# Four-layer PixArt kernel: self-attention scores in 64-row halves, one stack eviction, a tail in parts and a new order

**Profile.** How to read it: one execution, slowest core, us unless ns; L and a number is a source line. 1 busy time by engine, 2 the same in 40 slices (tenths; PEclk the granted TensorE clock), 3 DMA queues, 4 the chain that set the end, 5 groups by cost and what they waited for, 6 DMA issues and landing times.

```text
span 317.3 us, 8312 instructions; the slowest of 8 cores (313.4 to 317.3 us)
## 1 busy us (share of the span) xinstructions
PE 286.1 (90%) x3034; PEld 188.7 (59%) x3034; DVE 214.0 (67%) x862; ACT 201.0 (63%) x554; POOL 89.2 (28%) x140
## 2 busy tenths in 40 slices
PE   8599989999999979999999999598889999878776
PEld 3258546555666657777666766265569767534432
DVE  5846989589870246456789895979969979433231
ACT  5370575868689867977958964367735266526353
POOL 5000046520230054007274461666641100000110
PEclk9976899999999999999999999879999999999999
DMA  6799000000000000000000000000000000000000
GB/s 154 247 311 342 10 2 3 3 3 2 1 5 4 2 0 2 3 2 2 3 2 2 4 0 3 0 3 1 2 0 3 2 0 2 4 0 0 2 1 8
DMA packets 3032, 9.05 MB, mean 29 GB/s; under 512 B 739, under 2 KB 1968, under 8 KB 2608
## 3 DMA queue, kind: packets, MB, share of 16 engines
q1 hardware_dynamic: 2760, 8.48, 8.7%
q10 hardware_dynamic: 232, 0.05, 0.1%
HBM read 8.41 MB, written 0.07 MB: 27 GB/s over the span
## 4 chain that ended last, share of the span: by engine, by line
PE 51%; DVE 25%; ACT 11%; POOL 6%; issue 5%; DMA 1%; DVEq 0%; ACTq 0%; POOLq 0%
PE bank L1444 12%; DVE mmax L1359 4%; PE outputs L1741 4%; PE bank L1688 3%; PE bank L1557 3%; PE bank L1496 3%; PE bank L1597 3%; PE bank L1636 3%; PE bank L1460 3%; ACT PQ_others L1104 2%; DVE left L1384 2%; ACT L989 2%; POOL xhat L910 2%; POOL rstd L905 2%; PE bank L1582 2%
## 5 line engine op out<-in xcount | busy, mean ns | idle before, releaser
L1460 PE MATMUL bank<-spread_out 128*128 128x512 bf16 (+11 forms) x214 | 53.6, 328 | 3.9 <-ACT PQ_others L1104 1.4
L905 POOL TENSOR_TENSOR rstd<-veps,half_neg 128x1 f32<-128x1 f32 x27 | 15.1, 560 | 137.1 <-DVE veps L1172 137.0
L1359 DVE TENSOR_REDUCE mmax<-bank 128x1 f32<-128x512 f32 x64 | 40.9, 682 | 10.8 <-PE bank L1557 10.6
L1005 ACT ACTIVATE PT<-bank 128x512 f32<-128x512 f32 x64 | 34.8, 601 | 8.8 <-PE bank L1688 8.6
L1104 ACT ACTIVATE PQ_others<-bank,shift 128x77 f32<-128x77 f32 (+1 forms) x144 | 33.4, 335 | 8.1 <-DVE shift L1387 5.5
L1104 ACT ACTIVATE PQ<-bank,shift 128x77 f32<-128x77 f32 (+2 forms) x96 | 29.4, 407 | 10.6 <-DVE shift L1366 9.3
L1366 DVE TENSOR_REDUCE shift<-bank 128x4 f32<-128x308 f32 (+2 forms) x56 | 27.1, 515 | 10.7 <-PE bank L1597 8.5
L1460 PEld LDWEIGHTS bank<-spread_out 128*128 128x128 bf16 x214 | 20.5, 103 | 21.6 <-issue 3.2
L1262 DVE COPY PT<-bank 77x512 f32<-77x512 f32 (+2 forms) x32 | 21.7, 681 | 12.6 <-PE bank L1444 11.9
L1007 ACT ACTIVATE PT<-bank 77x512 f32<-77x512 f32 (+2 forms) x40 | 23.2, 596 | 5.3 <-PE bank L1444 4.8
L1444 PE MATMUL bank<-ident,PQ_others 128*77 128x128 f32 (+1 forms) x144 | 22.0, 279 | 3.0 <-POOL PQ_others L922 2.4
(11 more groups left out here) (163 smaller groups left out, 598.7 us busy)
## 6 DMA issues: line engine op xcount, KB each, us to landing
W<-in_w SPq DMA_DIRECT2D x1, 1920.0 KB, 26.2
ada_then_heads<-in_ada SPq DMA_DIRECT2D x1, 1664.0 KB, 10.3
Wg<-in_raw SPq DMA_DIRECT2D x1, 1088.0 KB, 19.0
rows<-in_row SPq DMA_DIRECT2D x1, 896.0 KB, 16.5
context_then_hidden<-in_wc SPq DMA_DIRECT2D x1, 512.0 KB, 13.4
rope<-in_rope SPq DMA_DIRECT2D x1, 512.0 KB, 20.2
vrows<-in_vrow SPq DMA_DIRECT2D x1, 448.0 KB, 12.1
W<-in_w SPq DMA_DIRECT2D x1, 384.0 KB, 19.8
```

What stands on the lines that cost most here:

```text
L905: pool.tensor_tensor(rstd[:, b, 0:n], veps[:, b, 0:n], half_neg[:, 0:n], ALU.pow)\
L1005: act.activation(to, frm, ACT.Exp, scale=SCALE).then_inc(ready_by_scalar.sem, 1)
L1359: dve.tensor_reduce(mmax[:, b, t, h:h + 1], src[:, :], AX, ALU.max).then_inc(empty, 1)
L1460: pe.matmul(to[:, 0:n], operands[:, 0:P], operands[:, 0:n], start=True, stop=True)
```

**Starting point.**

- time, median of 3 (lowest): 319.17 us (318.24)
- the profiled execution: 319.13 us, span 317.3 us on core 7, cores 313.4 to 317.3
- mean granted clock of TensorE: 0.972 to 0.983
- busy, of the span: PE 286.1 us (90%), DVE 214.0 (67%), ACT 201.0 (63%), POOL 89.2 (28%)
- chain that ended last: PE 51%, DVE 25%, ACT 11%, POOL 6%, issue 5%
- matmuls that only keep TensorE busy (line 1460): 214, 53.6 us busy

**Task.**

```python
q, k, v = heads(modulate(ln(x)) @ W_qkv + b_qkv)         # 16 heads of 8
attn = softmax(einsum('bqhd,bkhd->bhqk', q, k) / sqrt(8))  # 512 keys
x = x + gate * (einsum('bhqk,bhkd->bqhd', attn, v) @ W_proj + b_proj)
```

**Patch.** Each head of a pair gets one half of the 128 stack rows (48 product rows, 13 free rows, of which three carry the maxima), so a matmul for maxima or scores contracts 64 rows, and two heads of unlike parity stand next to each other in TensorE's order. Nothing needs zeroing in the first layer, and one operation evicts a query stack. The maxima reach their rows by two DMAs. Elsewhere: some blocks of cross attention and windows are subtracted on VectorE and exponentiated in one ScalarE operation (ONE_EXP); the last stages save outputs in parts of 128 columns, the third MLP goes in chunks of two, with the down product waiting for each; some small evictions go to VectorE; output biases are pieces of their own; table loads are placed ahead of the longest idle time; ranks, lags and tables of the list scheduler have new values.

```diff
-QK_ROWS = 2 * len(Q_PART) * D
-ROWS = QK_ROWS + 3
+HALF = P // 2
+MAX_ROWS = 3
+CHUNKS = [2 if s == CROSS2 else NI for s in range(NSTAGE)]
...
-    return [(g, kt, j) for g in range(G) for kt in range(T if s == SELF0 else 1) for j in range(HG // HI[s])]
+    if s == SELF0:
+        return [(2 * a + odd, kt, 0) for a in range(G // 2) for kt in range(T) for odd in range(2)]
+    return [(g, 0, j) for g in range(G) for j in range(HG // HI[s])]
...
-TK_LAGS = {4: 4, 2: 2, 6: 3, 5: 3, 1: 2}
-MX_AHEAD = 3
+TK_LAGS = {4: 4, 2: 3, 6: 4, 5: 3, 1: 2}
+MX_AHEAD = 4
...
-HOP = {'T': 0.211, 'V': 0.114, 'S': 0.245, 'P': 0.03}
+HOP = {'T': 0.141, 'V': 0.082, 'S': 0.245, 'P': 0.03}
-FILL_PART = 0.5
+FILL_PART = 0.518
-LAG = 4
-SKEW = 2
-SLACK = 0.069
-MATED, MATE_SLACK = 0.217, 0.954
+LAG = 8
+SKEW = 3
+SLACK = 0.046
+MATED = {"tk": 0.217, "mx": 0.08, "ex": 0.12}
+MATE_SLACK = 1.03
...
-EX_ON_V = [[0, 0, 0, 0], [2, 11, 10, 14], [10, 14, 10, 10], [0, 8, 0, 0], [7100], [7], [1]]
+EX_ON_V = [[0, 0, 0, 0], [4, 15, 10, 10], [3, 2, 0, 8], [13, 0, 2, 8], [27993], [12], [15]]
+ONE_EXP = [[0, 0, 0, 0], [4, 2, 11, 4], [8, 4, 8, 1], [0, 0, 0, 0], [0], [5], [6]]
...
                 if x[0] == "qstack" and x[1] == BOTH:
-                    for odd in range(2):
-                        ins = act.activation(QS[0:QK_ROWS, 2 * x[2] + odd, :], src[0:QK_ROWS, :], ACT.Identity,
-                                             scale=odd_rows[0:QK_ROWS, odd:odd + 1])
-                    ins.then_inc(empty, 1)
+                    act.copy(QS[:, x[2], :], src[:, :]).then_inc(empty, 1)
...
+                if one_exp(x):
+                    all_ = unturned(b, n)[:, 0:CB[s] * KEYS[s]]
+                    act.activation(all_, all_, ACT.Exp, scale=-1.0).then_inc(exps_made.sem, 1)
...
             for x in ACT_ORDER:
+                if x in LOAD_BEFORE:
+                    load_table(LOAD_BEFORE[x])
                 do(x)
-                if x in NEXT_TABLE:
-                    load_table(NEXT_TABLE[x])
...
-                    ins = pe.matmul(to[:, :], QS[0:QK_ROWS, h, at:at + P], KS[0:QK_ROWS, h // 2, :],
-                                    start=True, stop=True)
+                    r = half_rows(h % 2)
+                    ins = pe.matmul(to[:, :], QS[r, h // 2, at:at + P], KS[r, h // 2, :], start=True, stop=True)
...
-                    for pair in range(HI[s] // 2):
-                        ...
-                        ins = pe.matmul(to[:, at].rearrange("p (h q) -> p h q", h=2),
-                                        KS[0:ROWS, h // 2, kt * P:(kt + 1) * P],
-                                        QS[0:ROWS, h:h + 2, b * SH:(b + 1) * SH], start=True, stop=True)
+                    r = half_rows(odd)
+                    for i in range(HI[s]):
+                        pair = half * HI[s] + i
+                        ins = pe.matmul(to[:, i * SH:(i + 1) * SH], KS[r, pair, kt * P:(kt + 1) * P],
+                                        QS[r, pair, b * SH:(b + 1) * SH], start=True, stop=True)
```

More of the change, by code:

```diff
@@ L57 @@
 K_PART = [0, 1, 2, 0, 1, 0]
[L60 to L64, removed]
 PRODUCTS = len(Q_PART)
@@ L167, in with_sums @@
 def with_sums(items, s, lead):
-    out = []
+    out, lag = [], PV_LAG + PV_LAG % 2 if s == SELF0 else PV_LAG
     for n, x in enumerate(items):
         out += lead(n) + [x] if s == SELF0 else [x] + lead(n)
-        if n >= PV_LAG:
-            out += sums(items[n - PV_LAG], s)
-    for x in items[-PV_LAG:]:
+        if n >= lag:
+            out += sums(items[n - lag], s)
+    for x in items[-lag:]:
         out += sums(x, s)
@@ L182, in pv_of @@
     s = u[0]
[L183 to L185 removed]
+    if s < SELF2:
         g |= 1
@@ L198, in items_of, with mate_of @@
     return [("ex", u, g, kt, j) for j in range(HG // HI[s])]
+def mate_of(x):
+    if x[0] == "tk" and x[1][0] in CTX_OF and x[2] % 2:
+        return x[:2] + (x[2] - 1,)
+    if x[0] == "mx" and x[2] % 2:
+        return x[:2] + (x[2] - 1, x[3])
+    if x[0] == "ex" and x[1][0] == SELF0 and x[2] % 2:
+        return x[:2] + (x[2] - 1,) + x[3:]
+    return None
 def takes_output(x):
@@ L209, in sums, with saves_of @@
         return []
-    last = kt == (T - 1 if s == SELF0 else 0) and g % HB[s] == HB[s] - 1
-    return [("pv", u, g, kt)] + ([("save", u, g // HB[s])] if last else [])
+    if s >= SELF2:
+        return [("pv", u, g, kt), ("save", u, g)]
+    last = kt == (T - 1 if s == SELF0 else 0) and g == G - 1
+    return [("pv", u, g, kt)] + ([("save", u, 0)] if last else [])
+def saves_of(u):
+    return [("save", u, g) for g in range(G if u[0] >= SELF2 else 1)]
 def maxima_of(u):
@@ L232, in probabilities_of, with bias_row, bias_of @@
     half = len(maxima) // 2
[L233 to L236, removed]
+    ahead = half + 2 * ((MX_AHEAD + 1) // 2)
+    lead = maxima[:half] + ends[0] + maxima[half:ahead]
+    rest = maxima[ahead:]
+    last = len(rest) - 2
+    return lead + with_sums(items, s, lambda n: [] if n % 2 else rest[n:n + 2] + (ends[1] if n == last else []))
+def bias_row(u, which):
+    s = u[0]
+    i = GATE_OF.get((s, which))
+    if i is None:
+        return "cp0" if s == CROSS0 else "p3"
+    return i if i in BIASED else None
+def bias_of(u, which):
+    return [("bias", u, which)] if bias_row(u, which) is not None else []
 def post(s, b):
     u = (s, b)
-    out = [("oT", u, t) for t in range(TQ[s])] + [("onT", u), ("proj", u)]
+    out = bias_of(u, 0) + [("oT", u, t) for t in range(TQ[s])] + [("onT", u), ("proj", u)]
     if s in MLP_AFTER:
-        out += normed_by(u, 1) + [("hT", u, 1)]
-        out += [(n, u, i) for i in range(NI // HB[s]) for n in (("ha", "hb") if LAYER[s] == 1 else ("ha",))]
+        out += normed_by(u, 1) + [("hT", u, 1)] + bias_of(u, 1)
+        out += [(n, u, i) for i in range(NI // CHUNKS[s]) for n in (("ha", "hb") if LAYER[s] == 1 else ("ha",))]
         out.append(("down", u))
@@ L343, in needs_of @@
         if name == "onT" and s in (SELF0, WINDOW):
+            before[x].append(("gate", 0))
+        if name == "bias":
+            before[x].append(("gate", 0 if s < TOPK16 else NGB - 1))
+        if name == "v" and s == WINDOW or name == "down" and s == TOPK16:
             before[x].append(("gate", NGB - 1))
@@ L347, in needs_of @@
             if x[2] >= PQ_SLOTS[b]:
-                within[x].append(("S", ("ex", u) + item_range(s)[x[2] - PQ_SLOTS[b]], "T"))
+                within[x].append(("V" if one_exp(x) else "S", ("ex", u) + item_range(s)[x[2] - PQ_SLOTS[b]], "T"))
         if name == "keep":
@@ L363, in needs_of @@
             before[x] += items_of(x)
+            if s >= SELF2 and x[2] >= OUTPUTS:
+                before[x].append(("save", u, x[2] - OUTPUTS))
         if name == "k" and s == SELF2:
@@ L418, in mate @@
         x = queues[b, e][0][0]
-        return e == "T" and x[0] == "tk" and x[1][0] in CTX_OF and x[2] > 0 and order["T"][-1] == x[:2] + (x[2] - 1,)
+        return e == "T" and mate_of(x) is not None and order["T"][-1] == mate_of(x)
     def rank(x):
@@ L455, in program @@
         ended[x, e] = end
-        if x[0] in ("gate", "onT", "ha", "kb") and k == 0:
-            events["P"].append((end + 0.6 * (x[0] == "gate"), x))
-        if e == "P" and x[0] in ("ln", "keep", "cn"):
+        if e == "P":
             events["P"].append((start, x))
@@ L466, in program @@
             rest = rest[1:]
+        if e != "P" and x in bank_of and all(later == "P" for later, _ in rest):
+            banks[bank_of[x][0]][0] = end
         if not rest:
             whole[x] = end
-            if x in bank_of:
-                banks[bank_of[x][0]][0] = end
-            if x[0] == "save":
+            if x[0] == "save" and x == saves_of(x[1])[-1]:
                 outs[turns.index(x[1]) - len(turns)] = end
@@ L475, in program, with loads_before @@
     order["D"].append(streams[0][-1])
-    return [order[e] for e in "TVSPD"], bank_of, fill
+    return [order[e] for e in "TVSPD"], bank_of, fill, loads_before(order["S"], idle_before)
+def loads_before(order, idle_before):
+    users = [x for x in order if table_of(x)]
+    out = {}
+    for x, y in zip(users, users[1:]):
+        if table_of(x) != table_of(y):
+            between = order[order.index(x) + 1:order.index(y) + 1]
+            out[max(reversed(between), key=lambda z: idle_before.get(z, 0.0))] = table_of(y)
+    return out
 NEVER = float("inf")
 LATE = {('gate', 0): 26.0}
-HOP = {'T': 0.211, 'V': 0.114, 'S': 0.245, 'P': 0.03}
+HOP = {'T': 0.141, 'V': 0.082, 'S': 0.245, 'P': 0.03}
 TABLE_LOAD = 1.3
@@ new lines @@
+SKEW = 3
+SLACK = 0.046
+MATED = {"tk": 0.217, "mx": 0.08, "ex": 0.12}
+MATE_SLACK = 1.03
+KIND_RANK = {'pv': 0.331, 'oT': -0.943, 'q': -0.911, 'hT': -1.096, 'ln': -1.81, 'mT': -0.787, 'ex': -0.368, 'tk': -0.491, 'onT': -0.074, 'ha': -0.353, 'v': 0.479, 'hb': -0.482, 'k': -1.819, 'down': -0.251, 'stack': 0.924, 'm': 0.027}
+HASTE = 1.362
+STACK_RANK, STACK_HASTE = 0.162, 0
+ASIDE_RANK = 1.179
+RANK = [[0.083, 1.316, 0.014, 1.421],
```

(111 more changed lines are left out.)

200 lines of the change are left out of this document (97 added, 103 removed), and 2 rows, old and new, of the table n.

**Estimate beforehand.** VectorE and TensorE share the first self attention's time until about 80 us, then TensorE alone is full to 110; from 275 us pieces wait in a chain. 319.2 - 3.5 - 0.5 - 4 - 2 = 309.2 us, range 299.5 to 317.

**After the run.** New time over old: 1.034, so slower.

The changed kernel takes 328.97 us (median of 4, 328.38 to 331.03) against 318.71 us (median of 317.37, 318.24, 319.17 and 441.66): a ratio of 1.034 (95% interval 1.0309 to 1.037), 3.4% slower. The forecast was 309 us.

What follows compares the result with a forecast made beforehand.

Steps and rivals of the forecast that it cites:

- The halves: First self attention: heads using half the array's rows let neighbouring matmuls run side by side; 3.5 us saved.
- One stack eviction: First self attention: ScalarE's 16 query-stack evictions become 8, 5 us less work, but it mostly waits; 0.5 us counted.
- The middle: From 110 to 270 us: another order and ScalarE/VectorE split gain 2 us, the least certain term.
- The tail: From 275 us on, where each piece waits for the one before: the changes there gain 4 us.
- The table load: Tail: the load after the last exponential moves in front of an idle stretch, saving 1.2 us.
- The 0.89 us of activations: Tail, hidden layer: activations in two chunks, the down product following each, give 0.8 us.
- The saves in parts and the small evictions: Tail: saving in parts and moving small evictions to VectorE give some 2 us.
- The way to the other side: LAG 4 to 8 and subtractions on VectorE, fuller in the middle, give back 11 us: 321 us; slower had chance 0.07.

**Why the prediction was wrong.**

The main cause is TensorE's clock. The forecast counted engine time at 2.4 GHz throughout and had no term for the clock: that is the step that failed. In the changed kernel the mean granted clock fell from 0.975 to 0.912 (over the cores and executions), core 0 stood at 1.2 GHz for 61.4 us instead of 13.8, and matmuls that the end waits for took up to twice as long (eight transposes in the tail 1.92 us, with the clock held 1.03). More filler (matmuls that only keep TensorE busy), added without touching any engine's order, brought the changed kernel from 328.97 to a best execution of 315.99 us, with every core at 0.978 to 0.984 (median of four 322.71 us, as in the other three one or two cores still lost clock). More filler added to the kernel before made that one 1.1% slower, so it is not good in itself.

The second cause is that the new order is worth less than forecast even with the clock held: 315.99 us is 1% under the kernel before, not 3%.

The end of each stage, in us, on cores with much and little low clock:

| core | clock | first self attention | window stage | third layer's self attention | end |
|---|---|---|---|---|---|
| before, core 0 | 0.978 | 107.1 | 189.4 | 272.0 | 313.4 |
| before, filler added, core 0 | 0.978 | 108.2 | 192.1 | 276.2 | 318.0 |
| changed, core 0 | 0.905 | 112.2 | 199.0 | 280.3 | 324.8 |
| changed, filler added, core 0 | 0.978 | 112.9 | 193.7 | 275.0 | 313.7 |
| changed, filler added, core 6 | 0.994 | 111.8 | 189.8 | 271.2 | 309.9 |

- *The halves shorten the first self attention by 3.5 us: the mechanism was right, the size wrong.* Neighbouring matmuls do overlap: maxima and scores cover 29.7 us instead of 41.5, though only 18 to 22 of the 32 pairs of maxima start within 14 ns of each other. But with full 128-row matmuls in the same order and filler the stage ended only about 0.7 us later, on cores with the same low clock ahead of it, and the kernel took 328.96 us. The halves also keep the clock low longer: after 24 one-column matmuls it came back in 10 us with 64-row maxima and in 3.4 us with 128-row ones. These 10 us cost nothing that can be seen (the stage ended at 111.3 to 112.2 us with them on five cores, and at 111.8 to 112.5 on three cores without them, with filler added); 20 us of it did (115.4 us). The forecast had itself said that VectorE's maxima stay as they are. They do, at 40.5 us, but the new order spreads them: the last of them ended at 97.1 us on core 0 instead of 86.8, and at 96.8 on the core with the clock held. There the stage ended 4.7 us later than before (111.8 against 107.1), so this part belongs to the new order, not to the clock; which of its constants does it was not tried.
- *One stack eviction saves ScalarE 5 us, of which 0.5 counts: right in ScalarE's time* (10.1 to 4.7 us busy); nothing of it can be seen in the stage's end.
- *The middle gains 2 us: about right where the clock held, wrong as measured.* From the first self attention to the end of the third layer's it took 164.9 us before on core 0, with 10.2 us of low clock. With filler added to the changed kernel it took 162.1 or 162.2 us on the five cores with 6.8 us of low clock and 159.4 on the one with none, and 168.1 in the changed kernel's core 0, whose clock fell at 130, 171, 185 and 222 us.
- *The tail gains 4 us: mis-sized and then overturned.* It takes 41.4 us before and 38.7 with filler and the clock held, but 44.5 in core 0 of the changed kernel, where the clock was low from 287 to 301 and 311 to 318 us. The table load is out of the chain. The 0.89 us of activations between the hidden layer's two products became 0.48 us in the changed kernel, and 0.76 us of filler where filler was added, so that the 0.8 us forecast for it were half won and then spent. The saves in parts and the small evictions, forecast at 2 us, were not tried by themselves.
- *The way to the other side* was said to be stalls from the longer lag and the work on VectorE, 321 us. Slower was the outcome, but mainly by another mechanism, and by more.

The sum with the clock held is 4.7 - 5.5 - 2.7 = -3.5 us (core 6 of the table against core 0 before, its filler included), a third of the 10 us forecast. Core 0 of the changed kernel takes 0.4 + 8.7 + 5.8 = 14.9 us more than that core 6. Why the new order lets the clock fall at 130 and 171 us stays open. It is not the 64-row matmuls of the change, as none run there. With filler in more places the stretch at 171 to 195 us was gone on six cores of eight, the one at 130 to 155 us on one. With the scheduler's old constants and the halves kept the clock was 0.964 to 0.974, yet the kernel took 338.16 us, so the order matters for the clock and, apart from it, for the stalls.

**What to carry to other kernels.**

Where TensorE waits for others much of the time and a kernel holds its clock with filler, a change that shortens or reorders its work has to be priced with the clock line of the profile first. What a us at 1.2 GHz costs depends on the stage, and the cores of one execution show it. In the changed kernel the tail took 40.1 us with 6.8 us of low clock, 42.5 with 13.7 and 44.5 with 20.4: about 0.3 us for each. With filler added, the middle took 159.4 us with none, 162.1 or 162.2 with 6.8 and 165.5 with 13.6: 0.4 to 0.5 us for each. The 10 us at 37 to 47 us in the first self attention cost nothing visible.

With eight cores the slowest decides, so a program in which now and then a core loses its clock pays for the unluckiest one: with filler in more places the executions ran from 315.99 to 328.10 us, while seven of the kernel before stayed within 317.81 and 319.33. After any reordering, look at the granted clock by stretch before looking at stalls. Filler between one-column matmuls and behind them kept the clock at 37 to 47 us on seven cores of eight here, where a higher filler share alone had not on any; which of the two places did it was not tried.

**What the hardware showed that was not expected.**

- The clock fell with TensorE recorded busy the whole time (core 2 of the changed kernel, 34 to 38 us: busy 4.00 of 4 us, granted clock 0.90, and 0.50 from 38 to 46 us), so busy time in the records doesn't tell that it will hold.
- Cores that ran the same program in one execution were low for 37.5 us on one and 61.4 us on another (316.8 and 324.8 us).
- Less filler in the kernel before (74,816 columns instead of 90,016) put the end of the tail at 1.2 GHz in seven cores of eight, yet cost only 0.8%; more (135,328) cost 1.1%. Of these three amounts the one it had is the best.
